# A graph network's softmax stage: a quarter of the weighing of messages on ScalarE, and one addition on VectorE

**Trace summary.** One profiled execution on the slowest core, in us unless ns is written; L12 is line 12 of the kernel. 1 busy time (PEld: TensorE's weight loads), 2 busy tenths in 40 slices (PEclk: granted clock), 3 DMA queues, 4 the chain that ended last, 5 costly groups with the idle time before them and its releaser, 6 DMA issues. The chain is left out here.

```text
span 4456.4 us, 78163 instructions
## 1 busy us (share of the span) xinstructions
PE 3436.9 (77%) x15511; PEld 2330.1 (52%) x15511; DVE 3212.5 (72%) x7817; ACT 2212.9 (50%) x6682; POOL 2540.8 (57%) x2708
## 2 busy tenths in 40 slices
PE   4877878777889997587777778777777777739995
PEld 2655656555349996355445445454444454414443
DVE  4777777777676776457767667667677676689996
ACT  0666666666644443326556555555565565520002
POOL 2777777776001111677777777777777777731110
PEclk7778777787889998788888888888888888869997
DMA  6777777776754443578888888888887878848772
GB/s 161 190 191 193 192 189 193 191 189 177 297 186 122 131 130 112 161 223 245 240 249 239 250 246 238 246 250 236 250 243 239 251 236 249 250 174 319 301 304 81
DMA packets 538298, 953.73 MB, mean 214 GB/s; under 512 B 132321, under 2 KB 336354, under 8 KB 525154
## 3 DMA queue, kind: packets, MB, share of 16 engines
q0 software_dynamic: 115040, 475.92, 34.0%
q1 hardware_dynamic: 344738, 362.52, 30.0%
q10 hardware_dynamic: 78464, 114.72, 7.1%
HBM read 772.44 MB, written 180.39 MB: 214 GB/s over the span
## 5 line engine op out<-in xcount | busy, mean ns | idle before, releaser
L1708 PE MATMUL edgeso_ps<-edgeso_win,edgeso_pick 128*128 128x384 f32 (+2 forms) x2352 | 730.5, 475 | 501.4 <-DVE edgeso_msg L1830 500.8
L687 POOL DMA_INDIRECT firsto_gs<-ta,firsto_idx x784 | 771.0, 983 | 308.8 <-issue 219.9
L1642 POOL DMA_INDIRECT msg_s<-edgeso_msg,edgeso_to x784 | 776.3, 990 | 244.6 <-issue 227.3
L1635 POOL DMA_INDIRECT edgeso_rows<-tn,edgeso_idx x784 | 754.4, 962 | 247.6 <-issue 234.5
L1708 PEld LDWEIGHTS edgeso_ps<-edgeso_win,edgeso_pick 128*128 128x128 f32 x2352 | 484.9, 244 | 688.7 <-issue 616.1
L1902 ACT ACTIVATE edgeso_ftr<-edgeso_ps 128x128 f32<-128x128 f32 (+1 forms) x1176 | 295.4, 295 | 927.6 <-PE edgeso_ps L1708 895.9
L1885 ACT ACTIVATE edgeso_run<-edgeso_run,edgeso_weight 128x64 f32<-128x64 f32 x2944 | 722.8, 334 | 1.5
L1828 DVE TENSOR_TENSOR edgeso_fs<-edgeso_ps,edgeso_rows 128x1024 f32<-128x1024 f32 x196 | 239.2, 1221 | 561.3 <-DMA edgeso_rows<-tn,edgeso_idx 437.3
L1725 PE MATMUL edgeso_ps<-edgeso_we,edgeso_fe 128*128 128x256 f32 (+1 forms) x1960 | 554.6, 381 | 0.0
L727 PEld LDWEIGHTS firsto_ps<-ident,firsto_gs 128*128 128x128 f32 x1568 | 260.9, 246 | 365.1 <-DMA firsto_gs<-ta,firsto_idx 328.7
L727 PE MATMUL firsto_ps<-ident,firsto_gs 128*128 128x128 f32 x1568 | 287.3, 341 | 182.5 <-DMA firsto_gs<-ta,firsto_idx 182.2
(11 more groups left out here) (263 smaller groups left out, 5935.6 us busy)
## 6 DMA issues: line engine op xcount, KB each, us to landing
shared<-edgeso_msg ACTq DMA_DIRECT2D x196, 260.0 KB, 4.4
firsto_keyrow<-rowf SPq DMA_DIRECT2D x196, 256.0 KB
shared<-firsto_h ACTq DMA_DIRECT2D x196, 256.0 KB
second_h<-shared SPq DMA_DIRECT2D x98, 512.0 KB, 4.8
thirdo_h<-shared SPq DMA_DIRECT2D x196, 256.0 KB, 2.6
edgeso_fe<-in_fe SPq DMA_DIRECT2D x196, 256.0 KB, 4.6
edgeso_win<-tn SPq DMA_DIRECT2D x196, 192.0 KB, 7.7
firsto_target<-rowf SPq DMA_DIRECT2D x196, 128.0 KB
```

The source lines that it names most:

```text
L687: g.indirect_dma_start(gs[k][:, c, :], None, d.ta, bass.IndirectOffsetOnAxis(ap=idx[k][:, c:c + 1], axis=0)).then_inc(got[k], 16)
L1635: g.indirect_dma_start(rows[p][:, c, :], None, d.tn, bass.IndirectOffsetOnAxis(ap=idx[p][:, c:c + 1], axis=0)).then_inc(got[p], 16)
L1642: g.indirect_dma_start(d.msg_of[0], bass.IndirectOffsetOnAxis(ap=to[p][:, c:c + 1], axis=0), msg[0][p][:, c, :], None).then_inc(put[p], 16)
L1708: last = nc.tensor.matmul(ps[p % 2][:, c, a * D:b * D], pick[p][:, c * P:(c + 1) * P], win[p][:, a * D:b * D], start=False, stop=True, ski ...
```

**Old kernel.**

- time, median of 3 runs (lowest to highest): 4454.56 us (4453.42 to 4459.49)
- profiled execution, its own time: 4458.1 us
- span of its trace: 4456.4 us
- TensorE busy: 3436.9 us (77%)
- VectorE busy: 3212.5 us (72%)
- ScalarE busy: 2212.9 us (50%)
- GpSimd busy: 2540.8 us (57%)
- mean DMA rate over the span: 214 GB/s
- stage of the change: about 4000 to 4353 us

**Computes.**

```python
att = jnp.sum(q * k, axis=-1) * SCALE                       # 2 heads
m = jax.ops.segment_max(att, node_i, num_segments=N)
e = jnp.exp(att - m[node_i])
denom = jax.ops.segment_sum(e, node_i, num_segments=N)
scores = e / denom[node_i]
msg = (scores[:, :, None] * v).reshape(-1, OUT_DIM)         # 2 heads x 64
out_emb = jax.ops.segment_sum(msg, node_i, num_segments=N)
```

**Change tried.** Of the 32 message slots of a block, VectorE weighs slots 0 to 23, in two multiplications of 12. ScalarE weighs slots 24 to 31, one instruction for each slot and head (16 of 64 columns), with the weight as the scale of a copy. VectorE then adds slots 28 to 31 onto slots 24 to 27 (`fold`), in the turn of the next block, after that block's `denominators`. TensorE sums slots 0 to 27: three matmuls after each of VectorE's halves, and a last one after the fold. Before it writes into `prod`, ScalarE waits for TensorE's last matmul of two blocks earlier. ScalarE's loop is now over ten blocks with a first turn of its own. The hunk that names the two new semaphores is left out.

```diff
@@ -2131,6 +2131,8 @@
         R = SOFT_RING
         U = 2 * R
         TOP_UP = BANK // D
+        MINE = 3 * RUN // 4
+        STEPS = RUN // TOP_UP - 1
         run = [sb(f"run{p}", [P, RUN, MSG_W]) for p in range(R)]
         at_f, at_c = ([sb(f"{x}{p}", [P, 1]) for p in range(R)] for x in ("at_f", "at_c"))
         at = [sb(f"at{p}", [P, 1], i32) for p in range(R)]
...
@@ -2183,6 +2186,13 @@
                     v.wait_ge(wsum_ok, n)
                     v.wait_ge(den_ok, n * 2 - 1)
                     nc.vector.tensor_tensor(state_den, den[p][:, :], wsum[p][:, :], ALU.add).then_inc(den_ok, 1)
+
+                def fold(n, q):
+
+                    v.wait_ge(act_ok, n)
+                    nc.vector.tensor_tensor(prod[q][:, RUN - 2 * TOP_UP:RUN - TOP_UP, :],
+                                            prod[q][:, RUN - 2 * TOP_UP:RUN - TOP_UP, :],
+                                            prod[q][:, RUN - TOP_UP:RUN, :], ALU.add).then_inc(folded, 1)
 
                 def last_slots(n, p):
                     v.wait_ge(added, n)
@@ -2236,18 +2246,20 @@
                                                     ALU.subtract).then_inc(under_ok, 1)
                             if one_before:
                                 denominators(n - 1, b - 1, (p - 1) % R)
+                                fold(n - 1, (k - 1) % 2)
                             v.wait_ge(w_ok, n * 2)
                             for x in range(2):
-                                half = slice(x * RUN // 2, (x + 1) * RUN // 2)
+                                half = slice(x * MINE // 2, (x + 1) * MINE // 2)
                                 nc.vector.tensor_tensor(
                                     prod[k % 2][:, half, :].rearrange("p s (h f) -> p s h f", h=HEADS),
                                     run[p][:, half, 0:D].rearrange("p s (h f) -> p s h f", h=HEADS),
-                                    w[p][:, half, :].unsqueeze(3).to_broadcast([P, RUN // 2, HEADS, DK]),
+                                    w[p][:, half, :].unsqueeze(3).to_broadcast([P, MINE // 2, HEADS, DK]),
                                     ALU.mult).then_inc(prod_ok, 1)
                             nc.vector.tensor_scalar(state_top, top[p][:, :], 0.0, None, ALU.add)
                     turns(v, NB // U, body)
                     n = r * NB + NB
                     denominators(n, NB - 1, R - 1)
+                    fold(n, (U - 1) % 2)
                     for back in (1, 0):
                         last_slots(n - back, R - 1 - back)
                         sums(n - back, NB - 1 - back, R - 1 - back)
@@ -2257,7 +2269,7 @@
             @block.tensor
             def _(pe):
                 rounds = pe.value_load(m.runs[0:1, 0:1], min_val=1, max_val=EP // RUN + 1)
-                steps = RUN // TOP_UP
+                half = MINE // TOP_UP // 2
                 with pe.Fori(0, rounds) as r:
                     with pe.Fori(0, NB // U) as j:
                         for k in range(U):
@@ -2265,23 +2277,38 @@
                             for x in range(2):
 
                                 pe.wait_ge(prod_ok, n * 2 - 1 + x)
-                                for c in range(x * steps // 2, (x + 1) * steps // 2):
-                                    last = nc.tensor.matmul(ps[p], m.ident[:, :],
-                                                            prod[k % 2][:, c * TOP_UP:(c + 1) * TOP_UP, :],
-                                                            start=c == 0, stop=c == steps - 1)
+                                for c in range(x * half, (x + 1) * half):
+                                    nc.tensor.matmul(ps[p], m.ident[:, :],
+                                                     prod[k % 2][:, c * TOP_UP:(c + 1) * TOP_UP, :],
+                                                     start=c == 0, stop=False)
+                            pe.wait_ge(folded, n)
+                            for c in range(2 * half, STEPS):
+                                last = nc.tensor.matmul(ps[p], m.ident[:, :],
+                                                        prod[k % 2][:, c * TOP_UP:(c + 1) * TOP_UP, :],
+                                                        start=False, stop=c == STEPS - 1)
                             last.then_inc(added, 1)
 
             @block.scalar
             def _(act):
                 rounds = act.value_load(m.runs[0:1, 0:1], min_val=1, max_val=EP // RUN + 1)
                 with act.Fori(0, rounds) as r:
-                    with act.Fori(0, NB // R) as j:
-                        for p in range(R):
-                            n = r * NB + j * R + p + 1
+                    def body(i):
+                        for k in range(U):
+                            n, p = r * NB + i * U + k + 1, k % R
                             act.wait_ge(under_ok, n * 2)
                             nc.scalar.activation(corr[p][:, :], fall[p][:, :], ACT.Exp, scale=SCALE).then_inc(w_ok, 1)
                             nc.scalar.activation(w[p][:, :, :], under[p][:, :, :], ACT.Exp, scale=SCALE
                                                  ).then_inc(w_ok, 1)
+                            act.wait_ge(w_ok, n * 2)
+                            if not (first(i) and k < 2):
+                                act.wait_ge(added, n - 2)
+                            for s in range(MINE, RUN):
+                                for h in range(HEADS):
+                                    f = slice(h * DK, (h + 1) * DK)
+                                    last = nc.scalar.activation(prod[k % 2][:, s, f], run[p][:, s, f], ACT.Copy,
+                                                                scale=w[p][:, s, h:h + 1])
+                            last.then_inc(act_ok, 1)
+                    turns(act, NB // U, body)
 
             @block.gpsimd
             def _(g):
```

More of the change, by code:

```diff
@@ L2147, in l1_softmax_sources @@
         (at_f_ok, at_c_ok, at_ok, left_ok, off_ok, score_ok, most_ok, top_ok, under_ok, w_ok, wsum_ok, den_ok,
-         prod_ok, added, part_ok, old_ok, summed, passed, slots_ok) = (
+         prod_ok, act_ok, folded, added, part_ok, old_ok, summed, passed, slots_ok) = (
             sem(x) for x in ("at_f_ok", "at_c_ok", "at_ok", "left_ok", "off_ok", "score_ok", "most_ok", "top_ok",
-                             "under_ok", "w_ok", "wsum_ok", "den_ok", "prod_ok", "added", "part_ok", "old_ok", "summed",
+                             "under_ok", "w_ok", "wsum_ok", "den_ok", "prod_ok", "act_ok", "folded", "added", "part_ok",
+                             "old_ok", "summed",
                              "passed", "slots_ok"))
```

**After the run.** New time over old: 0.9948, so faster.

| | before | after |
|---|---|---|
| time, median of 4 runs (lowest to highest) | 4457.02 us (4453.42 to 4459.86) | 4432.66 us (4429.02 to 4440.49) |
| ratio, 95% interval | | 0.9948 (0.9931 to 0.9965) |
| span of the trace | 4456.4 us | 4438.0 us |
| first product to last PSUM reduction of the stage | 354.1 us | 329.0 us |

The kernel is 24.4 us faster by the medians. The forecast was 4431 us, in a range of 4423 to 4443.

What follows compares the result with a forecast made beforehand. VectorE's chain was taken to bound the stage, with TensorE nearly tied, and to remain the limit. Products less fold, 1.1 - 0.6 = 0.5 us; 50 x 0.48 = 24 us; 4454.6 - 24 = 4431 us, range 4423 to 4443.

Steps and rivals of the forecast that it cites:

- VectorE bounds the stage, TensorE is close behind: Stage from 4000 to about 4350 us: VectorE makes a block in about 6.97 us, TensorE's 16 passes take 7.0 us.
- Only a change that relieves both can help: In the 50-block stage, VectorE (busy 49.5 of 50 us) and TensorE (49.8) nearly tie, so both must be relieved.
- The products fall by 1.1 us a block: VectorE's two multiplications a block: 4.49 us before, about 3.4 us with 24 of 32 messages.
- The fold, VectorE's new addition of four slots onto four, costs about 0.6 us: VectorE's new 512-element addition: about 0.68 us, some 0.07 overlapping neighbours; net 0.5 us a block off VectorE's chain.
- ScalarE fits in: ScalarE's 16 weighings: 0.245 us each, 3.9 us a block, 4.4 with exponentials, within 6.5 us and done before the fold.
- TensorE drops off the limit: TensorE falls from 16 to 14 matmul passes a block, about 6.1 us, and stops limiting by itself.
- The messages keep up: Message traffic in the stage rises from 304 to about 327 GB/s, and the DMA engines have room.
- The strongest way to the other side, a lower clock for a TensorE with gaps: TensorE, waiting for the fold, gets less clock: 7.6 us a block, about 4482 us; slower by over 0.2% given 0.05.

**Why the prediction was right.**

The main cause of the gain: VectorE's chain of instructions set the length of each of the 50 blocks, and the change took 0.48 us off it, 7.03 to 6.55 us, while it also cut TensorE's matmul passes from 16 to 14 a block, so that they did not become the limit. That is 24 us; the kernel went from 4457.02 to 4432.66 us, ratio 0.9948 (0.9931 to 0.9965), where 4431 us was forecast. That the forecast gain of 24 us meets the measured 24.4 this closely is in part luck, as the interval reaches from about 16 to 31 us; the block times carry the mechanism.

- **VectorE bounds the stage, TensorE is close behind.** Right. With TensorE's passes cut from 16 to 14 and VectorE left as it was, the block stayed at 7.03 us and the ratio was 1.0007 (0.9997 to 1.0016). With ScalarE weighing its 8 of the 32 slots, no addition on VectorE and TensorE left at 16 passes, the block only fell to 6.85 us and the kernel took 4449.98 us beside 4458.39 of the kernel before, with TensorE busy 280 of 280 us.
- **Only a change that relieves both can help.** Too strong. Relief of TensorE alone brought nothing, but relief of VectorE alone brought 8.4 us, a third of the gain. The forecast had put 16 passes at 7.0 us by dividing TensorE's busy time, short waits included; back to back, in the run just named, they take 6.85 us. The two engines were 0.18 us apart and not tied, a term of that step mis-sized by 0.15 us. It did not enter the sum, since the change moves both.
- **The products fall by 1.1 us a block.** Right: 4.49 to 3.42 us.
- **The fold, VectorE's new addition of four slots onto four, costs about 0.6 us.** Right: 683 ns long, 0.61 us from its start to the next, where 0.68 less 0.07 had been estimated between two instructions of other sizes. Nearly all of it lies on the chain: without it, and with four of the 32 slots left out of the sum, the block took 6.00 us and the kernel 4407.10 us, 25.6 us less than the changed kernel. The first 0.03 us fill a wait for the exponentials, which ends 0.10 us after the addition to `den` where no fold follows it; so its price is 0.58 us, and 1.07 less 0.58 is 0.49 us, where the block lost 0.48. The Trainium skill, VectorE: DVE Perf Modes, section "The TRN2 errata — SBUF-src ops pay a fixed extra latency per instruction", gives a float32 addition of two tensors of N elements (N+151)/0.96 ns; estimates from it are 691 ns for the addition of 512 and, taken over to the multiplication of 1536, 1757 ns. The trace has 683 and 1750 ns, 1.2% and 0.4% less, and the measured values hold here.
- **ScalarE fits in.** Right. Its 16 weighings took 3.93 us of a 6.55 us block (0.246 us each, 0.245 forecast) and ended 2.6 us ahead of the fold that needs them. With them replaced by one unweighted copy of about 1.06 us, the block stayed at 6.55 us and the kernel took 4434.31 us, the same within the spread. The Trainium skill, ScalarE: Activation LUTs, section "What ACT_TABLE_LOAD costs", counts 186 ns + 0.833 ns per element, 93 ns more for a per-partition operand, and an overlap of some 93 ns between neighbours. An estimate from it for 64 elements is 332 ns of length and 239 ns from start to start. The trace is close: 334 ns long, 246 ns apart.
- **TensorE drops off the limit.** Right: 14 passes take 6.00 us (6.1 forecast; 14/16 of 6.85 is 5.99, and the block of the run without the fold was 6.00), and in the changed kernel TensorE was busy 238.8 of 250 us, waiting for VectorE in between.
- **The messages keep up.** Right: 324 GB/s at a DMA share of 0.83, with 327 forecast, and 355 GB/s at 0.92 was reached when the block took 6.00 us.
- **The strongest way to the other side, a lower clock for a TensorE with gaps.** It did not happen. In the changed kernel the granted clock was 1.00, the upper of its two levels (2.4 GHz), from 4060 to 4310 us, with TensorE busy 238.8 of the 250 us. It was 1.00 too in the run with 14 passes and VectorE as before, where TensorE was idle 31 of 280 us, about 0.8 us of each block.

**What to carry to other kernels.**

Where two engines are almost level, price both: here the first 0.18 us a block came from relieving VectorE alone, nothing from TensorE alone, and the rest needed both. Moving work to an idle engine is worth what it takes off the chain less what it puts back on it: 1.07 us of products came off, 0.58 us for the new addition went on, and 3.93 us on ScalarE were free. Read an engine's true need as its instructions back to back, since a busy share near 100% can hold short waits.

**What was not expected of the hardware.**

TensorE's trace showed it busy 279.48 of 280 us in the kernel before, and cutting two of its 16 passes still changed nothing. The 0.18 us a block between its need of 6.85 us and the 7.03 us of the block was hidden in that figure. The waits of TensorE's weight loads did give a sign of it. Between 4010 and 4350 us of the kernel before, some 48 blocks, they waited 40 times for VectorE's products, for up to 1.0 us, where the ordinary gap is 0.2 us:

```profile
PEld softs_ps L2269 <- issue: 166.9, 698, 0.2
PEld softs_ps L2269 <- DVE softs_prod L2242: 28.5, 40, 1.0
```

How much the waits were worth showed only when VectorE was relieved, with no addition on it and TensorE still at 16 passes: 0.18 us a block.
